# Both expert lookups of a step moved to its top on TensorE

## The chip, the cores and the metric

The kernel runs on one core of a Trainium2 chip. The metric is the device time of one execution in microseconds (us); of several executions the median counts. TensorE's granted clock stands in the profile as a share of 2.4 GHz: 1.00 is that level, 0.50 is 1.2 GHz.

## The reference

Eight sequences of 256 tokens with 256 features pass through one decoder layer: a retention block, a cross attention with 16 heads, and a mixture of 8 experts of which each token uses two. The change lies in the last part:

```python
logits = jnp.einsum('btd,de->bte', x, gate_w)
probs = jax.nn.softmax(logits, axis=-1)
expert_weights, expert_indices = jax.lax.top_k(probs, TOP_K)
expert_weights = expert_weights / expert_weights.sum(-1, keepdims=True)
for i in range(E):
    wi = jnp.where(expert_indices == i, expert_weights, 0.0).sum(-1)
    h = jax.nn.silu(jnp.einsum('btd,df->btf', x, w1[i])) * jnp.einsum('btd,df->btf', x, w3[i])
    out = out + jnp.einsum('btf,fd->btd', h, w2[i]) * wi[..., None]
```

## The kernel before

Every engine has a program of its own, and they meet at semaphores. The first 450 us compute the two attention blocks in a pipeline over the eight sequences and write each token's row, with its weight, into a list by expert in DRAM. VectorE then makes a table of 39 slots: a slot is 128 rows of one expert. `tab_count` holds, for each slot, the number of its expert counted from 1.

The second part, the loop of `expert_step`, is what the change touches. For each slot TensorE makes three products: the two hidden products (`up`, L953, 96 products of 128x128 in all, since inputs and weights are split into a high and a low half in f16) and the second product (`down`, L964, 24 products with 256 columns). Between them ScalarE and VectorE form silu(u) * v, again in two halves. Weights lie in one of two buffers in `wsplit`; which one follows from whether the expert's number is odd. While one expert is computed, SyncE loads the next one's weights, ScalarE rounds them and VectorE forms the rests.

TensorE's step for slot sl works ahead: first `hidden_products` for slot sl + 2 (LAG), then `x_rows`, two transposes (L935) of the rows of slot sl + 4 (XLEAD), then `down` for slot sl. The loop has 12 passes of three steps (PE_UNROLL) and three steps behind it; the first step's predecessors are computed ahead of the loop.

Which buffer a product reads is found at run time by TensorE's sequencer, the part that reads TensorE's program, does register work, waits and branches itself, and hands products and weight loads over to the array. `expert_count` (L940) loads one entry of `tab_count` from SBUF into a register, with a check of its bounds. `buffer` (L978 and L1000) is the count modulo 2. Two branches follow, each over one copy of the products: one copy for either buffer (L979 and L982 for up, L1001 and L1003 for down). Ahead of the branches stand the waits: for up on the split weights (up_split), on the rows (xT_lo), and on h and su, by which VectorE and ScalarE have read the PSUM ring; for down on the split weights (down_split), on the hidden halves (hT_lo), and on yw, by which VectorE has read the y of the slot before (L1376). L992 and L933 are the waits ahead of the transposes.

Off TensorE, L1335 and L1339 are VectorE's product and rest of the hidden values, L591 and L598 ScalarE's silu and rounding, L1203 VectorE's rest of the weights, L424 and L430 GpSimd's loads of rows and its adding of y to the output in DRAM.

Of the kernel before, what the change touches and what calls it, by code (L numbers as in the profile page):

```python
# [41 lines left out]
LAG = 2  # L42
# [53 lines left out]
def build(nc, x, ctx, pos, w_q, w_k, w_v, wq, wk, wv, wo, wo_b, gate_w, w1, w3, w2, out):  # L96
# [3 lines left out]
    with ExitStack() as stack:  # L100
# [558 lines left out]
        def _(pe):  # L659
# [271 lines left out]
            def x_rows(k, count):  # L931

                pe.wait_ge(loaded[k % XBUFS], count)  # L933
                for kb in range(KB):
                    last = nc.tensor.transpose(ring[3][:, kb * P:(kb + 1) * P], xrec[k % XBUFS][:, kb * P:(kb + 1) * P], ident[:])  # L935
                last.then_inc(S["xT_ps"], 1)

            def expert_count(sl):

                return pe.snap(pe.to_reg(pe.value_load(tab_count[0:1, bass.ds(sl, 1)], min_val=1, max_val=NE)))  # L940

            def up(k, mat, off, name):

                r = ring[(2 * k + mat) % TURNS]
                xs_hi, xs_lo = xT[k % TURNS][:, 0], xT[k % TURNS][:, 1]
                for f in range(FB):
                    for kb in range(KB):
                        at = mat * KB * F + kb * F + f * P  # L950
                        w_hi, w_lo = wsplit[:, off + at:off + at + P], wsplit[:, off + WSIZE + at:off + WSIZE + at + P]
                        for n, (w, rows_) in enumerate(((w_hi, xs_hi), (w_hi, xs_lo), (w_lo, xs_hi))):
                            last = nc.tensor.matmul(r[:, f * P:(f + 1) * P], w, rows_[:, kb, :],  # L953
                                                    start=(kb == 0 and n == 0), stop=(kb == KB - 1 and n == 2))
                last.then_inc(S[name], 1)

            def down(k, off):

                h_hi, h_lo = hT[k % TURNS][:, 0], hT[k % TURNS][:, 1]
                for f in range(FB):  # L960
                    at = 2 * KB * F + f * D
                    w_hi, w_lo = wsplit[:, off + at:off + at + D], wsplit[:, off + WSIZE + at:off + WSIZE + at + D]
                    for n, (rows_, w) in enumerate(((h_hi, w_hi), (h_hi, w_lo), (h_lo, w_hi))):
                        last = nc.tensor.matmul(ring[3][:, BANK:BANK + D], rows_[:, f, :], w,  # L964
                                                start=(f == 0 and n == 0), stop=(f == FB - 1 and n == 2))
                last.then_inc(S["y_ps"], 1)

            def hidden_products(sl, k, count):

                pe.wait_ge(S["up_split"], count * UP_PARTS)  # L970

                pe.wait_ge(S["xT_lo"], sl + 1)


                pe.wait_ge(S["h"], sl - 1)
                pe.wait_ge(S["su"], sl)

                buffer = pe.snap(pe.to_reg(count % 2))  # L978
                with pe.If_eq(pe.to_reg(buffer), 1):  # L979
                    up(k, 0, 0, "u_ps")  # L980
                    up(k, 1, 0, "v2_ps")
                with pe.If_ne(pe.to_reg(buffer), 1):  # L982
                    up(k, 0, 2 * WSIZE, "u_ps")
                    up(k, 1, 2 * WSIZE, "v2_ps")

            def expert_step(sl, k, loads):

                if k < SLOTS - LAG:
                    hidden_products(sl + LAG, k + LAG, expert_count(sl + LAG))
                if k < SLOTS - XLEAD:  # L990

                    pe.wait_ge(S["xT_lo"], sl + XLEAD)  # L992
                    x_rows(k + XLEAD, loads)

                count = expert_count(sl)
                pe.wait_ge(S["down_split"], count)
                pe.wait_ge(S["hT_lo"], sl + 1)

                pe.wait_ge(S["yw"], sl)
                buffer = pe.snap(pe.to_reg(count % 2))  # L1000
                with pe.If_eq(pe.to_reg(buffer), 1):  # L1001
                    down(k, 0)
                with pe.If_ne(pe.to_reg(buffer), 1):  # L1003
                    down(k, 2 * WSIZE)
# [8 lines left out]
            pe.wait_ge(S["xT_lo"], 2)  # L1013
            x_rows(2, 16)
            pe.wait_ge(S["tab"], 1)
            hidden_products(1, 1, expert_count(1))
            pe.wait_ge(S["xT_lo"], 3)
            x_rows(3, 2 * 16)
            with pe.Fori(0, LOOPED // PE_UNROLL) as it:
                for k in range(PE_UNROLL):  # L1020
                    expert_step(it * PE_UNROLL + k, k, 16 * it + 16 * ((k + XLEAD) // XBUFS + 1))
            for sl in range(LOOPED, SLOTS):
                expert_step(sl, sl, 16 * ((sl + XLEAD) // XBUFS + 1))
# [398 lines left out]
```

## Time and profile before

| | us |
|---|---|
| median of 3 runs | 829.96 |
| lowest and highest of the runs | 829.65, 837.33 |
| the profiled execution | 824.65 |
| its span, first to last instruction | 823.1 |
| TensorE's products, busy | 690.4 (84% of the span) |
| VectorE, busy | 482.4 (59%) |
| ScalarE, busy | 327.6 (40%) |
| GpSimd, busy | 204.0 (25%) |

A busy share is a mean over a span whose two parts have different limits; what the change can touch is read from the second part alone, from about 470 us on. Register work, waits and branches of a sequencer don't count as busy; they have rows of their own, with the engine's name and a q (PEldq is TensorE's sequencer). A product's end is modelled by the profiler, its start is not. "issue" as what ended an idle time means that no semaphore did.

### The profile page before, as it was taken

Reading aid. Unit: us, or ns where it says so; the run is one execution under the profiler, and the core shown is the slowest. Engines: PE = TensorE matmul, PEld = TensorE weight load, DVE = VectorE, ACT = ScalarE, POOL = GpSimd, SP = SyncE. Lnnn points to the kernel's source line nnn. Section 1 sums busy time; section 2 is a strip of 40 time slices with the busy share of each in tenths; the row PEclk is TensorE's granted clock in tenths of the full one; section 3 lists DMA queues with packets and bytes.
Section 4 is the critical chain, followed back from the end, with each engine's and each line's share of the span. In section 5 each row is a group of like instructions: output and inputs, shape, how many; then the busy total and the mean of one; then the engine's idle time right before and its main releaser. Section 6 shows DMA issues by size and latency. Waiting matters only on the chain.

```text
span 823.1 us, 20058 instructions
## 1 busy us (share of the span) xinstructions
PE 690.4 (84%) x7624; PEld 566.8 (69%) x7625; DVE 482.4 (59%) x903; ACT 327.6 (40%) x383; POOL 204.0 (25%) x257
## 2 busy tenths in 40 slices
PE   5597988979888898887863688999999999999994
PEld 4475656656566666665442677898888898988893
DVE  7366767577685876858585455454454737453431
ACT  3237354462553625445530434343434334432220
POOL 5002023132231222322242112223222222222222
PEclk9786886959769598695655699999999999999998
DMA  8100010000101000000015244334151524211110
GB/s 281 46 1 27 1 39 27 14 26 26 38 26 38 1 26 13 26 13 6 33 39 197 73 165 124 90 78 128 32 178 28 180 32 137 73 23 31 31 29 8
DMA packets 32053, 49.03 MB, mean 60 GB/s; under 512 B 4273, under 2 KB 25522, under 8 KB 32018
## 3 DMA queue, kind: packets, MB, share of 16 engines
q1 hardware_dynamic: 20050, 31.74, 11.3%
q0 software_dynamic: 9216, 14.19, 8.5%
q10 hardware_dynamic: 2752, 2.63, 0.9%
q8 instruction: 22, 0.36, 0.2%
q14 instruction: 13, 0.11, 0.0%
HBM read 36.80 MB, written 12.67 MB: 60 GB/s over the span
## 4 chain that ended last, share of the span: by engine, by line
PE 56%; DVE 20%; issue 9%; ACT 7%; POOL 6%; ACTq 1%; DMA 1%; DVEq 1%; POOLq 0%
PE psum L953 22%; PE psum L964 13%; PE psum L705 5%; PE psum L716 3%; DVE wsplit L1142 3%; ACT wsplit L492 3%; DVE wsplit L1203 2%; POOL est L328 2%; POOL xs L405 2%; ACT est L485 2%; DVE st L1090 2%; DVE m L1135 2%; PE psum L696 1%; PE psum L800 1%; PE psum L747 1%
## 5 line engine op out<-in xcount | busy, mean ns | idle before, releaser
L953 PE MATMUL psum<-v,wsplit 128*128 128x128 f16 x2496 | 145.8, 221 | 2.5 <-issue 2.5
L953 PEld LDWEIGHTS psum<-v,wsplit 128*128 128x128 f16 x2496 | 143.3, 99 | 3.9 <-issue 3.0
L1335 DVE TENSOR_TENSOR est<-psum,est 128x1024 f32<-128x1024 f32 x39 | 47.7, 1223 | 115.5 <-PE psum L953 115.2
L430 POOL DMA_INDIRECT out_dram<-x,meta x39 | 62.2, 1596 | 131.8 <-DVE x L1376 123.8
L964 PE MATMUL psum<-wsplit,KS 128*128 128x256 f16 x624 | 72.5, 273 | 11.8 <-issue 8.1
L591 ACT ACTIVATE est<-psum 128x1024 f32<-128x1024 f32 x39 | 39.9, 1023 | 105.3 <-PE psum L953 105.3
L964 PEld LDWEIGHTS psum<-wsplit,KS 128*128 128x128 f16 x624 | 58.9, 98 | 24.3 <-issue 17.8
L1142 DVE TENSOR_TENSOR wsplit<-est,wsplit 128x1024 f16<-128x1024 f32 x48 | 62.8, 1308 | 21.4 <-ACT wsplit L492 21.0
L953 PE MATMUL psum<-xn,wsplit 128*128 128x128 f16 x1248 | 71.8, 219 | 2.4 <-DVE est L1335 1.2
L953 PEld LDWEIGHTS psum<-xn,wsplit 128*128 128x128 f16 x1248 | 70.0, 98 | 4.9 <-issue 4.7
L1203 DVE SCALAR_TENSOR_TENSOR wsplit<-raw_w,wsplit 128x2048 f32 (+1 forms) x24 | 54.2, 2290 | 22.0 <-ACT wsplit L516 17.5
L328 POOL TENSOR_SCALAR_AFFINE_SELECT est<-est 128x512 f32<-128x512 f32 (+1 forms) x48 | 41.5, 872 | 83.8 <-ACT est L485 83.8
L1135 DVE TENSOR_REDUCE m<-psum 128x4 bf16<-128x1024 f32 (+1 forms) x48 | 57.4, 1211 | 4.8 <-PE psum L747 4.8
L424 POOL DMA_DIRECT2D xrec<-xs x41 | 23.7, 578 | 143.3 <-issue 139.7
L485 ACT ACTIVATE est<-psum 128x1024 f32<-128x1024 f32 x48 | 48.7, 1017 | 21.0 <-PE psum L764 20.4
L492 ACT ACTIVATE wsplit<-est 128x1024 f16<-128x1024 f32 x48 | 50.4, 1051 | 16.2 <-POOL est L328 16.2
L598 ACT ACTIVATE KS<-est 128x1024 f16<-128x1024 f32 x26 | 27.4, 1053 | 59.9 <-DVE est L1335 59.9
L516 ACT ACTIVATE wsplit<-raw_w 128x2048 f32 (+1 forms) x24 | 44.8, 1904 | 12.1 <-PE psum L964 9.6
L365 POOL TENSOR_SCALAR ve<-ag 128x2 f32<-128x2 f32 x24 | 5.4, 226 | 175.1 <-DVE ag L1096 175.0
L405 POOL DMA_INDIRECT xs<-rec_,dest_i x32 | 34.5, 1079 | 48.4 <-DVE dest_i L1196 41.1
L1339 DVE TENSOR_TENSOR KS<-est,KS 128x1024 f16<-128x1024 f32 x26 | 31.8, 1223 | 22.5 <-ACT KS L598 22.5
L780 PE MATMUL psum<-vx,wsplit 128*128 128x33 f16 x384 | 22.8, 186 | 22.2 <-DVE wsplit L1142 18.1
(216 smaller groups left out, 1202.7 us busy)
## 6 DMA issues: line engine op xcount, KB each, us to landing
raw_w<-in_L_ffn_w_dram SPq DMA_DIRECT2D x24, 1024.0 KB, 5.1
xrec<-xs POOLq DMA_DIRECT2D x42, 130.0 KB, 2.4
cin<-in_ctx_dram SPq DMA_DIRECT2D x8, 256.0 KB, 2.9
xin<-in_x_dram SPq DMA_DIRECT2D x8, 256.0 KB, 3.1
out_dram<-x ACTq DMA_DIRECT2D x8, 256.0 KB, 2.1
out_dram<-x,meta POOLq DMA_INDIRECT x39, 3.8
xs<-padrec ACTq DMA_DIRECT2D x4, 130.0 KB, 2.4
xs<-padrec SPq DMA_DIRECT2D x4, 130.0 KB, 2.4
```

What stands on the lines that cost most here:

```text
L328: return nc.gpsimd.affine_select(out=t, in_=t, pattern=pattern, compare_op=op, fill=fill, base=base_, channel_multiplier=cm)
L405: pool.indirect_dma_start(out=xs, out_offset=bass.IndirectOffsetOnAxis(ap=dest_i[:, col:col + 1], axis=0), in_=rec[c][:, j, :], in_offset= ...
L430: pool.indirect_dma_start(out=out_rows, out_offset=bass.IndirectOffsetOnAxis(ap=meta[k % UNROLL][:, 0:1].bitcast(U32), axis=0), in_=yw[k % ...
L485: nc.scalar.activation(dst, src, ACT.Exp, scale=SCALE).then_inc(exp_ready[u], 1)
L492: nc.scalar.activation(e_hi[:, 2 * BANK * u:2 * BANK * (u + 1)], est[u % 3][:, :], ACT.Copy).then_inc(S["e_hi"], 1)
L516: nc.scalar.activation(dst, raw_w[:, at], ACT.Copy, scale=WSCALE).then_inc(S["up_hi" if part < UP_PARTS else "down_hi"], 1)
L953: last = nc.tensor.matmul(r[:, f * P:(f + 1) * P], w, rows_[:, kb, :], start=(kb == 0 and n == 0), stop=(kb == KB - 1 and n == 2))
L964: last = nc.tensor.matmul(ring[3][:, BANK:BANK + D], rows_[:, f, :], w, start=(f == 0 and n == 0), stop=(f == FB - 1 and n == 2))
L1135: V.tensor_reduce(dst.rearrange("p (i o) -> p o i", o=2), place(f"s{u}", bt.par).rearrange("p (o i k) -> p o i k", o=2, k=nk), AX.X, ALU.m ...
L1142: V.tensor_tensor(e_lo[:, at], est[u % 3][:, :], e_hi[:, at], ALU.subtract).then_inc(S["e_lo"], 1)
L1203: V.scalar_tensor_tensor(lo, raw_w[:, at], WSCALE, hi, ALU.mult, ALU.subtract).then_inc(S["up_split" if part < UP_PARTS else "down_split"], 1)
L1335: V.tensor_tensor(h[:], ring[(2 * k + 1) % TURNS][:, :], su[:], ALU.mult).then_inc(S["h"], 1)
```

## The change

`buffer_of` makes the parity of a count. `expert_step` now looks up, at its top, the count of its own slot and the parity of it, for down, and then the count and parity of slot sl + 2, for up; `hidden_products` gets its parity as an argument instead of making it behind its waits. In front of down only the waits and the branches remain. The lookup ahead of the loop is written the same way. Products, transposes, waits, buffers and the other engines' programs stay.

```diff
+            def buffer_of(count):
+
+                return pe.snap(pe.to_reg(count % 2))
+
-            def hidden_products(sl, k, count):
+            def hidden_products(sl, k, count, buffer):
                 pe.wait_ge(S["up_split"], count * UP_PARTS)
                 pe.wait_ge(S["xT_lo"], sl + 1)
                 pe.wait_ge(S["h"], sl - 1)
                 pe.wait_ge(S["su"], sl)
-                buffer = pe.snap(pe.to_reg(count % 2))
                 with pe.If_eq(pe.to_reg(buffer), 1):
                     up(k, 0, 0, "u_ps")
                     up(k, 1, 0, "v2_ps")
...
             def expert_step(sl, k, loads):
+                count = expert_count(sl)
+                buffer = buffer_of(count)
                 if k < SLOTS - LAG:
-                    hidden_products(sl + LAG, k + LAG, expert_count(sl + LAG))
+                    ahead = expert_count(sl + LAG)
+                    hidden_products(sl + LAG, k + LAG, ahead, buffer_of(ahead))
                 if k < SLOTS - XLEAD:
                     pe.wait_ge(S["xT_lo"], sl + XLEAD)
                     x_rows(k + XLEAD, loads)
-                count = expert_count(sl)
                 pe.wait_ge(S["down_split"], count)
                 pe.wait_ge(S["hT_lo"], sl + 1)
                 pe.wait_ge(S["yw"], sl)
-                buffer = pe.snap(pe.to_reg(count % 2))
                 with pe.If_eq(pe.to_reg(buffer), 1):
                     down(k, 0)
...
-            hidden_products(1, 1, expert_count(1))
+            second = expert_count(1)
+            hidden_products(1, 1, second, buffer_of(second))
```

## Rows read from the trace of the kernel before

**Rows 1.** The page's chain that ended last, by line, shares of the span.

```profile
PE psum L953 22%; PE psum L964 13%; PE psum L705 5%; PE psum L716 3%; DVE wsplit L1142 3%; ACT wsplit L492 3%; DVE wsplit L1203 2%; POOL est L328 2%; POOL xs L405 2%; ACT est L485 2%; DVE st L1090 2%; DVE m L1135 2%; PE psum L696 1%; PE psum L800 1%; PE psum L747 1%
```

**Rows 2.** Busy us (instructions) by engine, PE, PEld, DVE, ACT, POOL; clock; DMA.

```profile
470.00:816.00 346.00, 321.58 (x4641) 298.79 (x4638) 170.94 (x213) 125.50 (x135) 82.17 (x75) 1.00 0.32 82
```

**Rows 3.** Waits from 470 us on: who for whom, us, times, longest.

```profile
DVE est L1335 <- PE psum L953: 108.6, 28, 6.8
PE psum L964 <- issue: 11.7, 28, 0.8
PE psum L953 <- issue: 3.4, 5, 2.3
PE psum L964 <- DVE x L1376: 2.9, 2, 1.6
```

**Rows 4.** Order of time, TensorE's products: start, us, count, idle before.

```profile
612.38 5.53 PE L953 MATMUL psum<-xn,wsplit 128*128 128x128 f16 x96
617.74 0.39 PE L935 MATMUL psum<-ident,xrec 128*128 128x128 f32 x2
618.48 2.79 PE L964 MATMUL psum<-wsplit,KS 128*128 128x256 f16 x24 [0.35 <-issue]
621.11 5.52 PE L953 MATMUL psum<-v,wsplit 128*128 128x128 f16 x96
```

**Rows 5.** Groups by line from 470 us: busy, mean ns, idle before.

```profile
L964 PE MATMUL psum<-wsplit,KS 128*128 128x256 f16 x624 | 72.5, 273 | 11.8 <-issue 8.1 <-DVE wsplit L1203 1.8 <-DVE x L1376 1.6
L964 PE MATMUL psum<-wsplit,QS 128*128 128x256 f16 x312 | 36.2, 273 | 5.2 <-issue 3.7 <-DVE x L1376 1.2 <-DVE wsplit L1203 0.3
```

**Rows 6.** Sequencer's instructions (PEldq) before down: ns min/median/max, first, last start.

```profile
L992 PEldq ALU_OP  x1: 36/36/36, 616.8 to 616.8; - x1
L940 PEldq FUSED_REGOPS  x2: 42/100/157, 617.0 to 617.4; - x2
L940 PEldq TENSOR_LOAD <-tab_count x1: 297/297/297, 617.1 to 617.1; - x1
L940 PEldq SEQ_ASSERT  x1: 18/18/18, 617.7 to 617.7; - x1
L940 PEldq MOVE  x1: 29/29/29, 617.7 to 617.7; - x1
L1000 PEldq FUSED_REGOPS  x1: 104/104/104, 617.9 to 617.9; - x1
L1003 PEldq COMPARE_BRANCH  x1: 75/75/75, 618.3 to 618.3; - x1
```

**Rows 7.** The same, at the top of the next step.

```profile
L940 PEldq FUSED_REGOPS  x3: 41/42/152, 619.2 to 619.9; - x3
L940 PEldq TENSOR_LOAD <-tab_count x1: 302/302/302, 619.3 to 619.3; - x1
L975 PEldq EVENT_SEMAPHORE  x1: 51/51/51, 620.0 to 620.0; - x1
L978 PEldq FUSED_REGOPS  x1: 99/99/99, 620.2 to 620.2; - x1
L979 PEldq COMPARE_BRANCH  x1: 210/210/210, 620.4 to 620.4; - x1
```

**Rows 8.** Order of time, weight loads left when L992 and the top begin.

```profile
616.68 1.05 PEld L953 LDWEIGHTS psum<-xn,wsplit 128*128 128x128 f16 x18
619.14 1.84 PEld L964 LDWEIGHTS psum<-wsplit,KS 128*128 128x128 f16 x17
```

**Rows 9.** Order of time, transposes and products behind them, before the loop.

```profile
92.96 0.60 PE L696 MATMUL psum<-ident,xn 128*128 128x128 f32 x4
93.49 0.39 PE L742 MATMUL psum<-KS,QS 64*128 64x256 f16 x4
```

**Rows 10.** A top behind the loop's jump: branch, then product.

```profile
L982 PEldq COMPARE_BRANCH  x1: 75/75/75, 585.9 to 585.9; - x1
586.02 4.19 PE L953 MATMUL psum<-xn,wsplit 128*128 128x128 f16 x72 [0.30 <-issue]
```

## Prediction

> **What bounds the kernel now.** I read the page first: its slices and its chain. The two costliest lines of the chain that ended last are TensorE's expert products, L953 (the two hidden products, "up", 22% of the span) and L964 (the second product, "down", 13%) [rows 1]. From about 470 us to the end of the loop TensorE is busy over nine tenths of the time at a granted clock of 1.00, the level of 2.4 GHz [rows 2]. Next the waits of that stretch: VectorE and ScalarE wait for TensorE (108.6 us for L953 in one row), and TensorE waits 11.7 us before L964 and 3.4 us before L953 for "issue", its own sequencer, and 2.9 us for VectorE's y [rows 3]. So what is left to win or lose here is the sequencer's time.
>
> The order of time shows where. Two steps stand in [rows 4]: up takes 5.52 us, the two transposes 0.39, then TensorE idles 0.35 before down (2.79), and the next up follows down with no gap. Over the 39 slots the two L964 groups have 11.8 + 5.2 = 17.0 us of idle ahead of them [rows 5]; 2.9 of it are the last two slots, which wait for VectorE's y [rows 3].
>
> Last, the sequencer's own instructions in the step of 618 us. After it has handed over the transposes it looks up the expert of down: an address (42 ns), the load from SBUF (297), a check on it (157 and 18), a copy (29), then L999's wait, the parity of the count (104) and two branches (0.21 and 0.075), from 617.0 to 618.4 [rows 6]; the first product of down starts right behind, at 618.48 [rows 4]. All 39 downs start so, about 0.06 us after the last branch. The gap is that lookup.
>
> At the top of the step the same lookup, waits and branch run from 619.2 to 620.7 (L979 at 620.4, and again 0.21 and 0.075) [rows 7], while the array still works on down: the first up product starts at 621.11, right behind down's last one [rows 4]. The lookup is hidden; of the 0.4 us in between some 0.07 is the start-up, and 0.3 is to spare.
>
> **How much is hidden is set by how far the sequencer runs ahead.** When it reaches L992 at 616.8, 18 weight loads of up are under way or still to come; when it reaches the top at 619.2, 17 of down's 24 are [rows 6, 7, 8]. The same number at two paces means a bound on the work handed over, about 16 pairs. Up's pairs are 0.058 us apart (1.05/18), down's 0.11 (1.84/17) [rows 8], so the lead is about 1 us before down and 1.8 us at the top; all tops from the third step on start 0.7 us after down.
>
> **The change, part by part.** (1) It takes the lookup and the parity from in front of down. There remain L992, L933, the transposes, two wait instructions and the branches. The lookup is 42+297+157+18+29 = 543 ns and five spaces between instructions. A space is about 0.06 us: eight instructions, 756 ns in sum, stand between 619.2 and L979 at 620.4 [rows 7]. So 0.83 us go; the parity (104 + 0.06) goes too, but the wait that it carried needs one more instruction of 51 + 0.06: 0.88 in all (0.78 in one step of three, whose address is already there). The gaps before down are below that, so down will start on the array's heels. What is that worth? Back to back a product starts before the modelled end of the transpose ahead of it: 92.96 + 0.60 against 93.49, an overlap of 0.07 [rows 9], at a place where the transposes follow each other as closely as in the loop. So the gain is the idle 17.0 - 2.9 = 14.1 and 36 x 0.07 = 2.5: **16.6 us**. Bounds: 14.1 without the overlap, 19.7 if down could follow at the 0.12 us or less by which the transposes follow each other (two take 0.39, four 0.60 [rows 4, 9]).
>
> (2) It puts the second lookup at the top, ahead of the first. Neighbouring register operations come out as one FUSED_REGOPS, so I write the new top as: address 42, load 302, check 152 and 18, copy with parity and the next address about 130, load 302, check 152 and 18, copy with doubling and parity about 115, two waits 51 each, branch. That is 1.33 us of instructions and 11 spaces of 0.06, 1.97 us to the branch, where it is 1.2 now: 0.75 more, 0.65 in the step whose address is there, 0.77 behind the loop's jump; mean 0.72. These lengths are estimates from [rows 6, 7]. If nothing merges, it is the whole lookup and parity, 0.99 (mean 0.96); if a branch takes one of the waits, about 0.62.
>
> What of it is hidden is the spare time of each top. It goes by the branches passed: each jump over an unused body costs about 0.27 (207 and a space). Reading all 36 tops that follow a down: 21 have 0.00 to 0.12 us spare (mean 0.05; among them 11 of the 12 behind the loop's jump, where up is late already: L982 starts at 585.9, and up comes at 586.02 after an idle 0.30), 9 have about 0.30, 6 have about 0.58 [rows 4, 7, 10]. So 21 x 0.67 + 9 x 0.42 + 6 x 0.14 = **18.7 us** lost. With a mean of 0.96 it is 27.3, with 0.62 it is 15.1.
>
> (3) The parity no longer stands behind the waits. In the last two slots, where VectorE's y ends the wait, that is up to 0.1 us each (0.104 + 0.06, less what a wait of 0.051 + 0.06 takes): **0.1 us** gained. No DMA, no queue of SyncE or GpSimd and no semaphore moves; behind the lookups only TensorE's own products queue. The waits themselves keep their order, and but for the last two slots what they wait for is early: the longest idle of L964 but those is put down to "issue" [rows 3].
>
> Sum: 18.7 - 16.6 - 0.1 = **+2.0 us**. The profiled execution took 824.65 us (span 823.1), so 826.7 on its scale; the median of the three runs is 829.96, 5.3 above it, and **832.0** on that scale, +0.2%.
>
> The lead itself is the place where a rule differs from the trace. The rows show 17 or 18 weight loads, with their products, left in both places [rows 8]. The Trainium skill, "Advanced Engine Details and Errata", section "Engine Queue Depths", gives TensorE a depth of 64 instructions. By that all 48 of a down would fit ahead, and the sum would be that of the second rival below; by the rows it is +2.0.
>
> **The rivals.**
> A. As above, the two about cancel: 826 to 838.
> B. The register operations do not merge, or the added instructions cost their full 0.96 at the top: 27.3 - 16.6 - 0.1 = +10.6, 840.6, slower. For it: TensorE's sequencer shows no overlap of two of its own instructions anywhere. Against it: L978's one instruction of 99 ns holds the parity and its copy, and the 41 ns behind the lookup at the top a copy and a doubling [rows 7]. It is slower by over 1% (+8.3) once the mean exceeds about 0.90.
> C. The lead isn't bounded by a number. With down no longer late the sequencer would hand it over some 0.5 us earlier (0.015 us an instruction, as in 0.7 us for 48), and the tops would nearly be hidden: 21 x (0.67 - 0.53) = 3 lost, 16.6 gained, -13.7, 816.3, faster. For it: down's 0.7 us is what an unhindered handing-over would also give. Against it: up's 192 instructions took from 612.4 to 616.8, 0.023 each, so something held them, and the number left is the same [rows 4, 6, 8].
> D. The gap before down doesn't close, since another wait of L999 ends there as soon as the lookup is gone: the 18.7 are lost and nothing comes back, 848.7. Against it: of the 17.0 us only 2.8 are put down to VectorE's y, in the last two slots, and 2.1 to its weights [rows 5].
>
> **How the numbers follow.** A 0.70, B 0.14, C 0.08, D 0.05, the rest anything. A measurement of this kernel can't tell less than about 1% (8.3 us) from no change. Faster by over 1% is C: 0.08. Slower by over 1% is most of B, and D: 0.18. The rest, 0.74, is within 1%. The range 826.0 to 841.0 holds A and B: the lower end has a mean of 0.62 and the tighter succession (15.1 - 19.7 - 0.1 = -4.7 with both, -1.6 with the first alone; -6.0 leaves room for the spread of the median), the upper end has B.
>
> **What would show it.** Right: L964's idle falls from 17.0 to some 3 us, and down starts about 0.2 us after the last transpose; L953, now nearly without idle, gets some 17 us of "issue" before it, 0.5 to 0.7 us at two tops in three; two lookups stand one behind the other ahead of L979, 1.9 to 2.0 us before the branch; the first still starts 0.7 us after down. Wrong: a top that starts well before 0.7 us (C); an idle before down that a VectorE wait ends (D); over 2.1 us from the first address to the branch (B).

## The result, and the profile after

The changed kernel takes 835.62 us (median of 22 runs) against 830.01 us for the kernel before (22 runs, same chip): a ratio of 1.0074, 95% interval 1.0057 to 1.0092, that is 4.7 to 7.6 us longer. That is within the 1% called "no change" ahead, and inside the range; but the sum said +2.0 us, and the interval leaves that out. The profiled execution took 836.31 us (span 834.7). It stands 11.7 us above the profiled one of before, more than the medians do, because that one lay 5.4 us under its median. Of these 11.7 us some 3.3 lie ahead of the loop (the first up starts at 460.69 us before and at 464.03 now), 2.5 in its first steps and 5.7 in the stretch that the table below counts; so what follows counts stretches inside the two traces, not spans.

The page of the changed kernel, the chain by line and three groups (busy, mean ns, idle before them). VectorE's lines stand 6 lower in the file than before, TensorE's L935, L953 and L964 have kept their numbers.

```profile
PE psum L953 23%; PE psum L964 10%; PE psum L705 5%; PE psum L716 3%; DVE wsplit L1148 3%; ACT wsplit L492 3%; DVE m L1141 2%; POOL xs L405 2%; POOL est L328 2%; ACT est L485 2%; DVE st L1096 2%; PE psum L696 2%; PE psum L800 1%; DMA out_dr
...
L953 PE MATMUL psum<-v,wsplit 128*128 128x128 f16 x2496 | 146.0, 220 | 12.0 <-issue 9.5
...
L953 PE MATMUL psum<-xn,wsplit 128*128 128x128 f16 x1248 | 73.4, 221 | 12.6 <-issue 10.5
...
L964 PE MATMUL psum<-wsplit,KS 128*128 128x256 f16 x624 | 72.4, 273 | 2.0 <-DVE x L1382 1.9
```

The page of the kernel before has these two rows for L953:

```profile
L953 PE MATMUL psum<-v,wsplit 128*128 128x128 f16 x2496 | 145.8, 221 | 2.5 <-issue 2.5
...
L953 PE MATMUL psum<-xn,wsplit 128*128 128x128 f16 x1248 | 71.8, 219 | 2.4 <-DVE est L1335 1.2
```

L964 has given up its idle time (11.8 us in the larger group before [rows 5], 2.0 now, and that is the last slots' wait for y), and L953's has grown from 2.5 + 2.4 us to 12.0 + 12.6. In the chain L964 goes from 13% to 10%, L953 from 22% to 23% [rows 1], and "issue" by itself from 9% to 10%. The waits of TensorE from 470 us on (engine, line, waited for: us in total, times, longest) say the same, with "issue" moved from one line to the other [rows 3]:

```profile
PE psum L953 <- issue: 20.1, 30, 2.1
PE psum L964 <- DVE x L1382: 3.0, 2, 1.9
...
PE psum L935 <- DMA xrec<-xs: 1.2, 2, 0.9
PE psum L964 <- issue: 0.3, 1, 0.3
```

A new row is the one for the rows of x (L935 behind the transfer into xrec): 1.2 us in two places. It is small here and matters later. Of L953's idle 4.1 us are put down to VectorE's rest of the rows (L1332) and not to "issue". The sequencer isn't held there, though: from 500 us on it has its usual spaces of 0.05 to 0.06 us, 0.10 at most, ahead of its waits at the top (L979, L980, L982), where the last slots' waits for y before down show 2.0 and 2.3 us in the kernel before. So this too is the sequencer's own time.

Three steps in order of time (start, us, count, idle before), as in [rows 4]; of the middle one only up is shown:

```profile
617.06 0.39 PE L935 MATMUL psum<-ident,xrec 128*128 128x128 f32 x2
617.29 2.78 PE L964 MATMUL psum<-wsplit,QS 128*128 128x256 f16 x24
620.95 5.53 PE L953 MATMUL psum<-xn,wsplit 128*128 128x128 f16 x96 [0.88 <-issue]
...
630.07 5.53 PE L953 MATMUL psum<-v,wsplit 128*128 128x128 f16 x96 [0.40 <-issue]
635.43 0.39 PE L935 MATMUL psum<-ident,xrec 128*128 128x128 f32 x2
635.66 2.78 PE L964 MATMUL psum<-wsplit,KS 128*128 128x256 f16 x24
638.44 5.53 PE L953 MATMUL psum<-v,wsplit 128*128 128x128 f16 x96
```

Down now starts 0.23 us after the first of its transposes (635.43 to 635.66), where it took 0.74 us (617.74 to 618.48) before. And up starts late behind down: 0.88 and 0.40 us of idle stand in the rows above; the third has none printed, since the modelled end of down covers it.

Added up from the starts of TensorE's instructions, over the 33 steps from the down of slot 3 to the down of slot 36. From each distance the regular pitch is taken off, that is the shortest distance of such neighbours in the traces (0.109 us from the last transpose to down and from down's last product to up):

| from one instruction's start to the next one's, us over 33 steps | before | after | difference |
|---|---|---|---|
| transposes to down | 17.45 | 0.68 | -16.8 |
| down to the next up | 2.05 | 22.63 | +20.6 |
| up to transposes (rows of x late) | 0.0 | 1.6 | +1.6 |
| the whole stretch | 290.77 | 296.51 | +5.7 |

The stretch alone is 5.7 us longer. That the medians differ by about as much (5.6) is partly chance, since each column is one trace: the traces of e3_mid_one and e6_early_alone below, two kernels that take as long as the kernel before, have 296.9 and 292.6 us for it. The first two rows are what repeats: those two traces have 19.0 and 17.8 us from transposes to down, and 2.3 and 2.2 us from down to up.

The sequencer at the top, 636.3 to 638.4 us (durations min/median/max, first and last start), as in [rows 7]:

```profile
L940 PEldq FUSED_REGOPS  x4: 142/160/169, 636.7 to 637.9; - x4
L940 PEldq TENSOR_LOAD <-tab_count x2: 297/298/299, 636.3 to 637.2; - x2
L940 PEldq SEQ_ASSERT  x2: 18/18/18, 636.9 to 637.8; - x2
...
L982 PEldq COMPARE_BRANCH  x1: 75/75/75, 638.3 to 638.3; - x1
```

Two lookups stand one behind the other: two loads, two assertions, and four merged register instructions of 142 to 169 ns. The first begins 0.68 us after down (635.66 to 636.33), as before.

### The profile page after: what moved, and what is told of

Read it like the earlier page. It is cut to its first block, busy times and chain, and to the rows that moved or that the text cites. A ratio compares the mean times of both kernels' runs of the same rounds, so it can differ in the third digit from the quotient of the medians.

```text
span 834.7 us, 19945 instructions
## 1 busy us (share of the span) xinstructions
PE 692.6 (83%) x7624; PEld 568.9 (68%) x7625; DVE 483.3 (58%) x903; ACT 328.1 (39%) x383; POOL 211.0 (25%) x257
## 4 chain that ended last, share of the span: by engine, by line
PE 54%; DVE 19%; issue 10%; ACT 6%; POOL 6%; DMA 2%; ACTq 1%; DVEq 0%; POOLq 0%
PE psum L953 23%; PE psum L964 10%; PE psum L705 5%; PE psum L716 3%; DVE wsplit L1148 3%; ACT wsplit L492 3%; DVE m L1141 2%; POOL xs L405 2%; POOL est L328 2%; ACT est L485 2%; DVE st L1096 2%; PE psum L696 2%; PE psum L800 1%; DMA out_dram<-x,meta 1%; PE psum L708 1%
## 5 line engine op out<-in xcount | busy, mean ns | idle before, releaser
L953 PE MATMUL psum<-v,wsplit 128*128 128x128 f16 x2496 | 146.0, 220 | 12.0 <-issue 9.5
L953 PEld LDWEIGHTS psum<-v,wsplit 128*128 128x128 f16 x2496 | 141.2, 98 | 19.5 <-issue 19.0
L430 POOL DMA_INDIRECT out_dram<-x,meta x39 | 69.4, 1779 | 125.4 <-DVE x L1382 116.4
L591 ACT ACTIVATE est<-psum 128x1024 f32<-128x1024 f32 x39 | 39.9, 1024 | 119.3 <-PE psum L953 119.2
L953 PE MATMUL psum<-xn,wsplit 128*128 128x128 f16 x1248 | 73.4, 221 | 12.6 <-issue 10.5
L953 PEld LDWEIGHTS psum<-xn,wsplit 128*128 128x128 f16 x1248 | 71.3, 99 | 16.1 <-issue 16.1
L964 PE MATMUL psum<-wsplit,KS 128*128 128x256 f16 x624 | 72.4, 273 | 2.0 <-DVE x L1382 1.9
L964 PEld LDWEIGHTS psum<-wsplit,KS 128*128 128x128 f16 x624 | 60.7, 98 | 9.4 <-issue 2.5
L424 POOL DMA_DIRECT2D xrec<-xs x41 | 23.8, 581 | 150.9 <-issue 133.5
```

The lines of the kernel that those rows point to most:

```text
L430: pool.indirect_dma_start(out=out_rows, out_offset=bass.IndirectOffsetOnAxis(ap=meta[k % UNROLL][:, 0:1].bitcast(U32), axis=0), in_=yw[k % ...
```

## The experiments

Every time below has beside it the kernel before on the same chip: 831.29 us for the first four runs, 831.53 us for the other four.

**e1_carry: no second lookup at all.** The changed kernel, but the count and the parity that the top looks up for slot sl+2 are kept in three pairs of registers, and down takes them from there two steps later.

```diff
+            kept = [(pe.alloc_register(f"kept_count{i}"), pe.alloc_register(f"kept_buffer{i}")) for i in range(3)]
+            def keep(k, count):
+                buffer = buffer_of(count)
+                for reg, value in zip(kept[k % 3], (count, buffer)):
+                    pe.reg_mov(reg, value)
+                return buffer
...
-                count = expert_count(sl)
-                buffer = buffer_of(count)
...
-                    hidden_products(sl + LAG, k + LAG, ahead, buffer_of(ahead))
+                    hidden_products(sl + LAG, k + LAG, ahead, keep(k + LAG, ahead))
...
+                count, buffer = (pe.snap(reg) for reg in kept[k % 3])
...
```

> The changed kernel with one lookup taken away: the count and parity that the top looks up for slot sl + 2 are kept in one of three pairs of registers, and down takes them from there two steps later, so no step looks up its own slot. Theory (the sequencer runs ahead by a bounded number of products; its own work costs what exceeds that cover): the gap before down closes as in the changed kernel (0.65 to 0.11 us from the last transpose to down, 18.9 us over 37 slots there) and the top stays as short as in the kernel before, so about 19.5 us faster than before: some 810. Rival 'every lookup costs its time wherever it stands': 36 lookups of 0.83 us less, 30 us, some 800. Rival 'another wait ends at down as soon as the lookup is gone': 830, with L964's idle still near 14 us and put down to VectorE.

Measured: 820.46 us, ratio 0.9896 [0.984, 0.9951]: faster, by 4 to 13 us. Over the same 33 steps, down to up is 1.91 us, as in the kernel before (2.05), so the loss at the top is the second lookup with its parity and nothing else of the change. Transposes to down fell to 4.8 us. But the expected 810 us was missed, for a wait that neither theory had: up to transposes holds 8.24 us in 7 places, five of them 0.87 to 1.86 us and 44 us apart. The waits (L935 is the transposes):

```profile
PE psum L935 <- DMA xrec<-xs: 6.7, 5, 1.7
```

One such place in order of time, TensorE and then GpSimd (L430 adds y to the output in DRAM, L424 loads a slot's rows):

```profile
655.79 5.52 PE L953 MATMUL psum<-v,wsplit 128*128 128x128 f16 x96
663.00 0.44 PE L935 MATMUL psum<-ident,xrec 128*128 128x128 f32 x2 [1.69 <-DMA xrec<-xs]
```

```profile
645.14 1.59 POOL L430 DMA_INDIRECT out_dram<-x,meta  x1 [6.47 <-DVE x L1392]
650.25 0.58 POOL L424 DMA_DIRECT2D xrec<-xs  x1 [3.52 <-issue]
651.92 2.79 POOL L430 DMA_INDIRECT out_dram<-x,meta  x1 [1.09 <-issue]
660.54 0.58 POOL L424 DMA_DIRECT2D xrec<-xs  x1 [5.83 <-issue]
```

GpSimd loads rows only when the y add ahead of them has landed. From the add of 651.92 to the next load it is 2.79 + 5.83 us, where the one of 645.14 takes 1.59 + 3.52; the rows then leave at 660.54 and TensorE has them at 663.00. In the same stretch (648 to 666 us) an expert's weights move; of the transfers issued there (count, KB, us to landing):

```profile
raw_w<-in_L_ffn_w_dram SPq DMA_DIRECT2D x1, 1024.0 KB, 5.6
xrec<-xs POOLq DMA_DIRECT2D x2, 130.0 KB, 2.4
```

Over the whole loop the y adds of this kernel (L430, from 510 us on: ns min/median/max, then us to landing):

```profile
L430 POOL DMA_INDIRECT out_dram<-x,meta x34: 1593/1595/3626, 513.8 to 796.4; - x34
...
DMA to landing us min/median/max: 3.7/3.8/8.1
```

and the row loads land in 2.2/2.4/2.6 us (in the kernel before the y add takes 3.9 us at most). So the rows' transfer isn't slow, its issue is late. e5 and e6 below take this up.

What makes a y add slow stands beside it. In the same place VectorE forms a rest of the weights (L1219 here, L1203 in the kernel before), and SyncE's load follows:

```profile
650.95 2.29 DVE L1219 SCALAR_TENSOR_TENSOR wsplit<-raw_w,wsplit 128x2048 f32 x1 [2.29 <-ACT wsplit L516]
```

```profile
653.27 0.37 SPq L293 DMA_DIRECT2D raw_w<-in_L_ffn_w_dram  x1
```

The add of 651.92 starts 0.97 us behind that instruction's start and ends 1.47 us behind its end. The ten traces have 374 y adds from 500 us on. The 25 that start 0.07 to 1.80 us behind the start of such an instruction take 2.0 to 3.7 us, until 1.44 to 1.53 us behind its end; the other 349 take 1.5 to 1.7 us. Where the load of weights then follows, the held add lands 4.2 to 4.9 us after its own end, and 1.8 to 2.2 us in the three cases without a load. In the trace of the kernel before no add is held, but narrowly: one starts only 0.02 us behind the instruction's start, and the others near it up to 0.7 us ahead. No run was made to shift the add or the instruction, so the cause is read from the traces alone.

And it needs no faster TensorE. In e3_mid_one, whose TensorE waits before down as in the kernel before, two adds are held and the rows behind them are late, 2.6 us in all; one of the two:

```profile
653.01 2.29 DVE L1205 SCALAR_TENSOR_TENSOR wsplit<-raw_w,wsplit 128x2048 f32 x1 [2.50 <-ACT wsplit L516]
```

```profile
653.08 3.69 POOL L430 DMA_INDIRECT out_dram<-x,meta  x1 [1.09 <-issue]
```

```profile
665.00 0.44 PE L935 MATMUL psum<-ident,xrec 128*128 128x128 f32 x2 [1.21 <-DMA xrec<-xs]
```

**e2_top_alone: the loss without the gain.** The kernel before, with a second lookup at the top that nobody uses; down keeps its own.

```diff
             def expert_step(sl, k, loads):
+                expert_count(sl)
                 if k < SLOTS - LAG:
```

> The kernel before with the other half of the change alone: a second lookup (address, load, check, bounds; no parity) stands at the top of each step, unused, and down's own lookup stays where it was. Theory: each top gets 0.65 to 0.77 us longer and hides what it has to spare, so about 18.7 us are lost, less 2.4 since down's address is already in a register then: some 846. Rival 'the top's lookups are covered by down' : 828 to 830. Rival 'every lookup costs its time': 36 x 0.73 = 26 lost, 856.

Measured: 843.93 us, ratio 1.0162 [1.0113, 1.0212], +12.6 us. Down to up is 18.95 us (2.05 before), transposes to down 13.59 (17.45 before). So a lookup at the top costs 16.9 us over 33 steps with down as it was; that it is less than the changed kernel's 20.6 agrees with the parity, which this kernel doesn't make there. Down gets 3.9 us back. Its lookup is shorter by 0.085 us (0.760 to 0.675, mean of 32 steps), as it finds the address in a register that the top has left; that makes 2.7 us, and the rest was not traced.

**e3_mid_one and e4_mid_two: how much the lead hides.** The kernel before, with one, then two, unused lookups between the two products of up, where up's own products are queued ahead of the sequencer.

```diff
                     up(k, 0, 0, "u_ps")
+                    expert_count(sl)
                     up(k, 1, 0, "v2_ps")
...
                     up(k, 0, 2 * WSIZE, "u_ps")
+                    expert_count(sl)
                     up(k, 1, 2 * WSIZE, "v2_ps")
```

(e4_mid_two has the added line twice in each place.)

> The kernel before with an unused lookup (0.64 us: load 0.36, check 0.21, bounds 0.08) between the two products of up, 48 products after its start, where no wait and no branch stands. Theory: there 16 or 17 pairs of 0.056 us, 0.9 us, are still to run when the sequencer comes to it, so it is hidden whole: within 2 us of 830, and no idle between the 48th and the 49th product. Rival 'every lookup costs its time': 36 x 0.64 = 23 lost, 853.

> The same with two unused lookups one behind the other at that place, 1.29 us. Theory: 0.9 us of it are covered, 0.35 to 0.45 us of idle appear in the middle of each of 37 ups, 13 to 17 us lost, 843 to 847. If the lead were bounded at 64 instructions (32 pairs, 1.8 us there) nothing would show: 830. Rival 'every lookup costs its time': 46 lost, 876.

Measured: 831.06 us with one, ratio 0.9985 [0.9952, 1.0019]: nothing, and no gap between the 48th and the 49th product. 839.85 us with two, ratio 1.0104 [1.0067, 1.0142]: +8.6 us, less than the 13 to 17 expected, and the gap is where the lookups are. In order of time, e4_mid_two:

```profile
628.93 2.84 PE L953 MATMUL psum<-v,wsplit 128*128 128x128 f16 x48
631.94 2.85 PE L953 MATMUL psum<-v,wsplit 128*128 128x128 f16 x48 [0.17 <-issue]
```

Each of the 33 ups is torn open in the middle, by 0.29 to 0.35 us beyond the pitch (0.35 to 0.45 was expected), 10.4 us in all. The lookups' instructions, those in the middle of up and the two others of a step together:

```profile
L940 PEldq FUSED_REGOPS  x153: 41/146/151, 600.1 to 823.0; - x153
L940 PEldq TENSOR_LOAD <-tab_count x98: 295/302/463, 600.2 to 822.7; - x98
L940 PEldq SEQ_ASSERT  x98: 18/18/18, 600.7 to 823.3; - x98
```

Two lookups are 2 x (302 + 146 + 18 and three spaces of 0.058 us) = 1.28 us; 0.31 of that shows, so 0.97 us was covered, and at up's pitch of 0.057 us that is 17 products. One lookup (0.64 us) goes under it whole. That is the same 17 or 18 that [rows 8] showed in two other places. The Trainium skill, "Advanced Engine Details and Errata", section "Engine Queue Depths", gives TensorE 64 instructions; an estimate from that figure, with weight loads and products counted together, is 32 pairs or 1.8 us of cover, and the two lookups would not have shown. These runs go by the smaller number, 17.

**e5_carry_early: the new wait taken away too.** The kernel of e1_carry, and GpSimd issues a slot's row load ahead of its wait for y instead of behind the y add, in four of six unrolled steps. (In the other two it stays, since VectorE's guard for the indices would need a wait on a value of zero there.)

```diff
             def expert_step(sl, made, read, k):
...
+                if k < UNROLL - 2:
+                    pool.wait_ge(S["xT_lo"], read)
+                    load_slot(sl + LOOK, k + LOOK)
                 pool.wait_ge(S["tab"], 1)
                 pool.wait_ge(S["yw"], made)
...
-                if k < UNROLL:
+                if UNROLL - 2 <= k < UNROLL:
...
+                    if k >= 2:
+                        dve.wait_ge(S["added"], 16 * (sl + XLEAD - UNROLL + 1))
                     rest_of_x(sl + XLEAD, k + XLEAD)
```

> The kernel of e1_carry with GpSimd's load of the rows of step sl+6 put ahead of its wait for y of step sl, in four of the six unrolled steps; in the two others (the fifth and sixth) it stays behind the y add. VectorE gets a wait for the y add of an earlier step, long done, before it overwrites that step's indices. Theory: e1_carry's rows were late because GpSimd could issue their load only when the slowed y add had ended. Then the gaps of 1.19, 1.74, 0.87 and 1.85 us between up and transposes in e1_carry (steps 5, 10, 15 and 20) go, the one of 1.86 us in step 25 (its load is one of those that stay) remains, up to transposes falls from 8.24 to about 2 us, and the time is 814 to 815 us. Rival: the transfer itself is slowed by the weights that share the DMA engines, and an earlier issue doesn't help: gaps in all of these steps, 820 us.

Measured: 814.72 us, ratio 0.9809 [0.9768, 0.985], where 814 to 815 was expected. That interval just touches the one of e1_carry (0.984 to 0.9951), so it is the traces that tell the two apart. Up to transposes is 1.91 us; the gaps of steps 5, 10, 15 and 20 are gone, and the two largest that are left are 0.45 us in step 24 and 0.86 in step 25 (1.86 in e1_carry), the steps whose loads were left behind the add. GpSimd's order of time around step 20 (L436 is the y add now), and TensorE's transposes of that step and the next:

```profile
642.60 0.59 POOL L424 DMA_DIRECT2D xrec<-xs  x1 [1.60 <-issue]
643.49 1.66 POOL L436 DMA_INDIRECT out_dram<-x,meta  x1 [0.30 <-issue]
650.35 0.58 POOL L424 DMA_DIRECT2D xrec<-xs  x1 [5.20 <-issue]
```

```profile
651.29 0.39 PE L941 MATMUL psum<-ident,xrec 128*128 128x128 f32 x2
...
659.62 0.39 PE L941 MATMUL psum<-ident,xrec 128*128 128x128 f32 x2
```

The y add of 643.49 is slow too (1.66 + 5.20 us to the next load; 2.79 + 5.83 in e1_carry, and the longest landing is 8.1 us in both kernels), but the rows that step 20 needs at 651.29 were loaded ahead of it, by 642.60, and the load of 650.35 has time until 659.62. The waits of TensorE that are left beside the last two slots':

```profile
PE psum L970 <- issue: 1.7, 6, 0.4
PE psum L959 <- issue: 1.3, 4, 0.5
PE psum L941 <- DMA xrec<-xs: 1.0, 2, 0.7
```

This version beats the kernel before by 1.9% (1.5 to 2.3) and the changed one by some 2.6% (0.9809/1.0074, each against the kernel before).

**e6_early_alone: the same loads in the kernel before.**

```diff
             def expert_step(sl, made, read, k):
...
+                if k < UNROLL - 2:
+                    pool.wait_ge(S["xT_lo"], read)
+                    load_slot(sl + LOOK, k + LOOK)
                 pool.wait_ge(S["tab"], 1)
...
-                if k < UNROLL:
+                if UNROLL - 2 <= k < UNROLL:
...
```

(This is GpSimd's and VectorE's edit of e5_carry_early, whole; TensorE's code is that of the kernel before.)

> The kernel before with the same earlier loads and VectorE's same wait, and TensorE's code untouched. Theory: in the kernel before the rows came in time in all steps (0 us between up and transposes), so there is nothing to gain: within 2 us of the kernel before, 829 to 832 us. If the earlier load or VectorE's wait were themselves worth something, some 5 us either way.

Measured: 829.93 us, ratio 0.9986 [0.9963, 1.0009]: nothing, as expected. Down still waits there as in the kernel before (17.84 us over the 33 steps, 17.45 before), and the rows come in time but for one place (1.32 us in step 25, whose load stays behind a held add). So the earlier load shows no worth of its own here, where late rows are few: none in the trace of the kernel before, 2.6 us in e3_mid_one. In e1_carry they were 8.24 us.

**e7_parity_back: the parity of down's expert made in front of down again.**

```diff
                 count = expert_count(sl)
-                buffer = buffer_of(count)
...
                 pe.wait_ge(S["yw"], sl)
+                buffer = buffer_of(count)
                 with pe.If_eq(pe.to_reg(buffer), 1):
```

> The changed kernel with one instruction put back: the parity of down's expert is made again in front of down, where the sequencer has about 0.4 us in hand, and no longer at the top. Theory: the top's chain is shorter by what that merged instruction is longer for it, about 0.1 us in each of 36 steps, and down still starts directly behind the transposes: 3 to 4 us under the changed kernel, about 832 us. Rival: the merged instruction costs the same with or without that parity: 835.5 us; or the parity in front of down shows again: above 836 us.

Measured: 835.4 us, ratio 1.0049 [1.0026, 1.0071] to the kernel before, against 1.0074 [1.0057, 1.0092] for the changed kernel: the intervals overlap, so the times alone don't tell the two apart. The trace does, for the mechanism: from the first instruction of the lookup to the end of the first up branch it is 2.09 us instead of 2.21 (mean of the 33 steps), and down to up falls from 22.63 to 19.55 us. Against that transposes to down rises from 0.68 to 2.05 us, in six places. The 3 to 4 us expected were 1.7 net at these two places: the time in hand ahead of down is enough in most steps and not in all. The median is the one that the first rival gave (835.5), but its reason, that the instruction costs the same without that parity, is not what the trace shows.

**e8_third: a third, unused lookup at the top of the changed kernel.**

```diff
             def expert_step(sl, k, loads):
+                expert_count(sl)
                 count = expert_count(sl)
```

> The changed kernel with a third lookup at the top whose result nobody uses. Theory: the cover that the queued products give at the top is used up, so that the third one counts in full: 0.65 us (load 0.30, its address, its two checks) in each of 36 steps, 23 us over the changed kernel, 859 us. Rival: the changed kernel's loss comes from the order of the two lookups or from the merged instructions and not from the length of the chain, so that a third, unused one hides in part: 836 to 848 us.

Measured: 858.42 us, ratio 1.0331 [1.0294, 1.0368]; that is 0.0257 above the changed kernel, or 21 us, where 23 were expected. Down to up is 44.68 us, 22.05 more than with two lookups, 0.67 in each of the 33 steps: the third counts in full. Down still starts directly on the transposes (0.06 us in the whole stretch):

```profile
634.84 0.39 PE L935 MATMUL psum<-ident,xrec 128*128 128x128 f32 x2
635.07 2.78 PE L964 MATMUL psum<-wsplit,KS 128*128 128x256 f16 x24
638.91 1.28 PE L953 MATMUL psum<-v,wsplit 128*128 128x128 f16 x20 [1.06 <-issue]
```

## Why the prediction came out as it did

The forecast was two large terms that nearly cancel, 18.7 lost and 16.6 gained. The mechanism of both is what the runs show; both sizes were off, and the net, +2.0, was too small by about 4. That the time still fell into the range is in part luck: the gain came out larger by 1.6 us than forecast and the loss by 3.5, and the two misses lie on opposite sides.

*Part (1), the gain at down: right in kind, too small.* Forecast 16.6 us for 36 steps, 15.2 for the 33 of the table; measured 16.8. What was mis-sized is the start without a gap. I took the overlap of 0.07 us from products behind the transposes of an earlier stage [rows 9]; the table's 0.68 us in 33 steps says that down follows the last transpose's start by the transposes' own pitch of 0.11 us in all but two steps. That is 0.16 us ahead of that transpose's modelled end (635.43 + 0.39 against 635.66), 0.09 us earlier than I took it, and is the succession of the upper bound given (19.7).

*Part (2), the loss at the top: the mis-sized term that decided the sum.* Forecast 18.7 us for 36 steps, 17.1 for the 33; measured 20.6. I forecast a chain longer by a mean of 0.72 us; from the lookup's first instruction to the end of the first up branch it went from 1.377 to 2.211 us (means of 33 steps), +0.834. The order of the instructions and the merging came out as written, two lookups one behind the other. The merged instructions are longer than I made them: in the top shown four of 157, 169, 163 and 142 ns, 631 together, where my list had 152, 130, 152 and 115, 549. That is 0.08 of the 0.11 us by which the chain is longer than forecast. The spare time read from the 36 tops (21 at 0.05, 9 at 0.30, 6 at 0.58; mean 0.20) was right: 0.834 - 0.20 = 0.63 us for 33 steps is 20.9, and 20.6 were measured. e8_third shows the same with the next lookup: no spare is left, and it counts in full.

*Part (3), the last two slots: too small.* From the end of VectorE's y to the start of down it is 0.54 and 0.53 us where it was 0.83 and 0.73, 0.5 us gained and not 0.1. The parity goes whole (0.16 us each time), since one wait instruction stands there as before, and the branches behind it came out shorter: the first took 0.331 and 0.225 us, now 0.218 and 0.208.

*Not in the sum: the rows of x.* I wrote that no queue of GpSimd moves. None of its instructions does, but a shift of under 1 us decides whether a y add falls into VectorE's rest of the weights, and the rows behind such an add can be late: 1.6 us in two places of the changed kernel, 8.24 in e1_carry, none in the trace of the kernel before, 2.6 in e3_mid_one. e5_carry_early takes most of them away by an earlier issue. Of the same kind is my own miss of e1_carry: I expected the whole gain at down, and half of it went into rows that came late behind held adds.

So +20.6 - 16.8 + 1.6 and 0.3 of small gaps is the 5.7 us of the table.

The rivals. **A** (the two about cancel, 826 to 838) is the case that came. **B** (nothing merges, a mean of 0.96, 840.6) did not: the instructions merged, and 0.834 stays under the 0.90 from which it was to decide. From the first instruction to the first branch's start it is 2.06 us in the mean, just under the 2.1 named as B's sign and above it in 8 of the 33 steps. **C** (the lead not bounded, 816.3) did not: the top still starts 0.68 us after down, now that down is no longer late, and e4_mid_two uses up the cover at 0.97 us. **D** (another wait before down, 848.7) did not: L964's idle is 2.0 + 1.3 us, 3.0 of them the last two slots; the smaller group:

```profile
L964 PE MATMUL psum<-wsplit,QS 128*128 128x256 f16 x312 | 36.2, 273 | 1.3 <-DVE x L1382 1.1 <-issue 0.3
```

What stays open: the first step of the loop. There up starts 2.05 us late instead of 1.17, and then runs 7.11 us instead of 5.53:

```profile
480.72 7.11 PE L953 MATMUL psum<-xn,wsplit 128*128 128x128 f16 x96 [2.05 <-issue]
...
480.00:490.00 10.00, 9.28 (x118) 9.06 (x119) 5.15 (x5) 4.39 (x5) 0.00 (x0) 0.83 0.39 133
```

The second row is the busy time of the engines in that stretch, with the granted clock, 0.83, near its end; in the kernel before it is 1.00. Between the levels of 2.4 and 1.2 GHz that mean says that the lower one held for a part of the stretch, right behind a longer idle. It cost 1.6 us there. All four kernels with more work at the top have such an up in that step (6.8 to 7.2 us; a clock of 0.83 in e2_top_alone, 0.91 in e7_parity_back, 0.87 in e8_third), and e1_carry, e5_carry_early and e6_early_alone have none (5.53 us, 1.00). But e3_mid_one and e4_mid_two have it too (7.16 and 7.15 us, 0.93 and 0.89), with the top as in the kernel before and an idle of 1.15 and 1.22 us ahead of it; so the longer lookup isn't needed for it. What brings it about stays open, and it is not in the table.

## What to carry to other kernels

Work of a sequencer is free only up to the time that the queued work ahead of it lasts. Before moving a lookup, count that cover at both places, and if the value was known earlier, keep it in a register (e1_carry) rather than load it a second time in a place that looks idle. When the pace of a loop shifts, ask what then falls together on the other engines: here y adds fell into an instruction of VectorE and held up the row loads behind them, and the rest of the gain came when these loads were issued ahead of the adds (e5_carry_early), a change worth nothing in the kernel before (e6_early_alone).

## What the hardware showed that I had not expected

- Merging register operations doesn't make them free. All of L940's FUSED_REGOPS in the loop (ns min/median/max), in the kernel before and in the changed one: nearly as many, but the median goes from 42 to 162.

```profile
L940 PEldq FUSED_REGOPS  x147: 41/42/157, 502.1 to 802.2; - x147
```

```profile
L940 PEldq FUSED_REGOPS  x151: 42/162/188, 500.1 to 808.6; - x151
```

- A y add of GpSimd (an indirect transfer to DRAM) that starts while VectorE forms a rest of the weights (2.29 us) is issued in 2.0 to 3.7 us instead of 1.6, and with the 1024 KB load of weights that follows it takes up to 8.1 us to land in e1_carry and e5_carry_early, 3.8 in the median. Direct row loads of 130 KB stay at 2.2 to 2.6 us in e1_carry (up to 3.6 in e5_carry_early).
- A second lookup put into up's middle costs 0.31 us and the first one nothing: the cover has a sharp edge, at about 17 queued pairs.
